# A decoder layer on one core: the gate's weight parts side by side in one stationary operand

## What was changed

The high part of the gate's weights goes to columns 0 to 95 of one stationary tile and the low part to columns 96 to 127 (8 columns of each are not zero). One matmul then gives both parts' products with one part of the tokens, so that a block of channels needs two matmuls (low tokens, high tokens) instead of three; low by low is now in the sum as well. The tokens' turn brings the two halves out as two column groups, and VectorE adds the bias to the low half and then the high half to that, one operation more in the chain. The tile for the raw weights is laid elsewhere in memory, since its former place was over the separate low part.

```diff
+GW = 32
-        gwT, gwT_raw = pair_over("gwT", [P, KD, P])
+        gwT = sb("gwT", [P, KD, P], F32R)
+            gwT_raw = sb("gwT_raw", [P, KD, P], F32, a)
...
-        for weight, came in ((laT, laT_raw), (gwT, gwT_raw)):
-            jobs.append((blocks(came, 0, 0, 1) + blocks(came, 1, 0, 1), weight, None, None))
+        jobs.append((blocks(laT_raw, 0, 0, 1) + blocks(laT_raw, 1, 0, 1), laT, None, None))
+        jobs.append((blocks(gwT_raw, 0, 0, 1) + blocks(gwT_raw, 1, 0, 1), [gwT[:, :, 0:P - GW], gwT[:, :, P - GW:P]], ("gate",), None))
...
+            if at is not None and at[0] == "gate":
+                return turned.rearrange("p (k c) -> p k c", k=KD)[:, :, 0:P - GW]
...
-                for n, w in enumerate((gwT, laT)):
+                for p in (1, 0):
                     for k in range(KD):
-                        ins = product(pe, bank[1][:, n * T:(n + 1) * T], lambda p: w[p][:, k, :],
-                                      lambda p: f_xT[u.slot][p][:, k, :], k == 0, k == KD - 1)
+                        pe.matmul(bank[1][:, 0:T], gwT[:, k, :], f_xT[u.slot][p][:, k, :],
+                                  start=p == 1 and k == 0, stop=p == 0 and k == KD - 1)
+                for k in range(KD):
+                    ins = product(pe, bank[1][:, T:2 * T], lambda p: laT[p][:, k, :],
+                                  lambda p: f_xT[u.slot][p][:, k, :], k == 0, k == KD - 1)
...
+                    if at is not None and at[0] == "gate":
+                        dve.tensor_tensor(dst[1], turned[:, :, 0:GW], hi[:, :, 0:GW], ALU.subtract).then_inc(s_wlo, 1)
+                    elif k is None:
...
-            LINKS = 10
+            LINKS = 11
...
-                link(u, dve.tensor_tensor(f_lg[:, :, :], bank[1][:, 0:TT * P].rearrange("p (i e) -> p i e", i=TT)[:, :, 0:EX],
+                logits = bank[1][:, 0:TT * P].rearrange("p (i e) -> p i e", i=TT)
+                link(u, dve.tensor_tensor(f_lg[:, :, :], logits[:, :, P - GW:P - GW + EX],
                                           gbrow[:, :].rearrange("p (o e) -> p o e", o=1).broadcast_to([P, TT, EX]), ALU.add))
+                link(u, dve.tensor_tensor(f_lg[:, :, :], logits[:, :, 0:EX], f_lg[:, :, :], ALU.add))
```

More of the change, by code:

```diff
@@ L442, in target @@
                 return part[:, at[1]:at[1] + 2, :].rearrange("p a b -> p (a b)")
+            if at[0] == "gate":
+                return part
             if at[0] == "every":
@@ L1555, in low_parts @@
                     turned, hi = from_bank(turned_job(n), blks, at), target(dst[0], at).bitcast(F32)
-                    if k is None:
+                    if at is not None and at[0] == "gate":
+                        dve.tensor_tensor(dst[1], turned[:, :, 0:GW], hi[:, :, 0:GW], ALU.subtract).then_inc(s_wlo, 1)
+                    elif k is None:
                         dve.tensor_tensor(target(dst[1], at), turned, hi, ALU.subtract).then_inc(s_wlo, 1)
```

## The program it belongs to

```python
logits = jnp.einsum('bsd,ed->bse', hidden_states, gate_w) + gate_b     # D = 256, E = 8 experts
scores = jax.nn.softmax(logits, axis=-1)
top_v, top_i = jax.lax.top_k(scores, TOP_K)                            # TOP_K = 2
val_sum = top_v.sum(axis=-1)
for e in range(E):
    count = (top_i == e).sum(axis=-1).astype(hidden_states.dtype)
    gate = count * val_sum
    inter = hidden @ wi.T + bi + (hidden @ lora_A[e].T) @ lora_B[e].T
    out = out + gate[..., None] * (jax.nn.relu(inter) @ wo.T + bo)
```

## Where the time went without the edit

| | |
|---|---|
| time, median of 3 runs | 667.46 us (663.58 to 672.2) |
| time of the profiled execution | 666.16 us |
| its span in the trace | 664.4 us |
| TensorE matmul busy | 613.0 us, 92%, 8338 matmuls |
| TensorE weight load busy | 574.6 us, 86% |
| VectorE busy | 475.5 us, 72%, 1133 instructions |
| ScalarE busy | 386.4 us, 58% |
| GpSimd busy | 370.2 us, 56% |
| mean granted clock of TensorE | 0.987 |

### Its profile

The page is one execution under the profiler, slowest core; times in us unless marked ns, Lnnn a source line. Parts: engine busy times, 40 slices in busy tenths (PEclk is TensorE's granted clock), DMA queues, the critical chain, the costliest instruction groups (busy, mean ns, idle before and its releaser), DMA issues.

```text
span 664.4 us, 21459 instructions
## 1 busy us (share of the span) xinstructions
PE 613.0 (92%) x8338; PEld 574.6 (86%) x8338; DVE 475.5 (72%) x1133; ACT 386.4 (58%) x853; POOL 370.2 (56%) x404
## 2 busy tenths in 40 slices
PE   2988999989896888799999999999999999999997
PEld 2766887878695777799999999999999999999997
DVE  8686678786564657988787677767777777877673
ACT  3573566776655656567578475574564456455432
POOL 5221389895973794776546545445455544643333
PEclk9999999998997799999999999999999999999999
DMA  9653354444544443211202301111001101100000
GB/s 234 171 125 101 80 123 125 110 107 120 152 127 138 131 142 120 72 57 48 73 18 72 120 18 40 35 39 41 17 25 41 39 0 39 39 16 1 17 17 33
DMA packets 79720, 50.27 MB, mean 76 GB/s; under 512 B 23049, under 2 KB 79633, under 8 KB 79633
## 3 DMA queue, kind: packets, MB, share of 16 engines
q1 hardware_dynamic: 79632, 49.07, 26.2%
HBM read 23.88 MB, written 12.58 MB: 55 GB/s over the span
## 4 chain that ended last, share of the span: by engine, by line
PE 63%; DVE 12%; issue 9%; ACT 5%; POOL 4%; SPq 4%; DMA 3%; POOLq 0%; DVEq 0%; ACTq 0%
PE banks L723 50%; PE banks L845 4%; PE banks L776 3%; PE banks L863 2%; POOL f_hT_lo L2092 2%; SPq L593 2%; DMA attn_scratch<-h_wn 1%; ACT L1287 1%; PE banks L881 1%; DVE p_xn L1606 1%; DVE m_hT_lo L1660 1%; SPq L578 1%; ACT m_hT_hi L1293 1%; PE banks L788 1%; ACT m_g L1287 1%
## 5 line engine op out<-in xcount | busy, mean ns | idle before, releaser
L2092 POOL TENSOR_TENSOR f_hT_lo<-f_hs,f_hT_hi 128x512 fp32r<-128x512 f32 x64 | 87.0, 1361 | 112.5 <-ACT f_hT_hi L1400 112.5
L2108 POOL TENSOR_TENSOR h_rh<-h_ms,mhalf 128x16 f32<-128x16 f32 x32 | 94.9, 2971 | 2.4 <-DVE h_wn L1864 1.9
L1831 DVE SCALAR_TENSOR_TENSOR f_hs<-banks,nbic,f_h 128x256 f32<-128x256 f32 x128 | 54.6, 478 | 47.5 <-PE banks L723 47.5
L723 PE MATMUL banks<-woT_hi,f_hT_lo 128*128 128x256 f32 x256 | 74.5, 291 | 0.3 <-POOL f_hT_lo L2092 0.3
L723 PE MATMUL banks<-f_adT_hi,lbT_lo 128*128 128x256 f32 x256 | 72.9, 285 | 0.6 <-DVE f_adT_lo L1819 0.6
L723 PE MATMUL banks<-f_adT_hi,lbT_hi 128*128 128x256 f32 x256 | 71.7, 280 | 0.0
L723 PE MATMUL banks<-f_xT_hi,wiT_lo 128*128 128x256 f32 x256 | 71.6, 280 | 0.0
L723 PE MATMUL banks<-f_adT_lo,lbT_hi 128*128 128x256 f32 x256 | 71.6, 280 | 0.0
L723 PE MATMUL banks<-f_xT_hi,wiT_hi 128*128 128x256 f32 x256 | 71.5, 279 | 0.0
L723 PE MATMUL banks<-f_xT_lo,wiT_hi 128*128 128x256 f32 x256 | 71.5, 279 | 0.0
L723 PE MATMUL banks<-woT_hi,f_hT_hi 128*128 128x256 f32 x256 | 71.1, 278 | 0.0
(11 more groups left out here) (268 smaller groups left out, 1976.2 us busy)
## 6 DMA issues: line engine op xcount, KB each, us to landing
h_qk<-p_qk SPq DMA_DIRECT2D x64, 128.0 KB
xin<-in_x_dram SPq DMA_DIRECT2D x16, 256.0 KB, 2.8
h_v<-p_v SPq DMA_DIRECT2D x128, 32.0 KB
attn_scratch<-h_wn SPq DMA_DIRECT2D x16, 256.0 KB, 2.7
m_w<-attn_scratch SPq DMA_DIRECT2D x16, 256.0 KB, 3.5
m_x<-in_x_dram SPq DMA_DIRECT2D x16, 256.0 KB, 3.1
x_scratch<-m_y SPq DMA_DIRECT2D x16, 256.0 KB, 2.4
c_x<-x_scratch SPq DMA_DIRECT2D x16, 256.0 KB, 2.7
```

Of the source, the lines that this page charges most:

```text
L723: ins = pe.matmul(acc, left(a), right(b), start=first and n == 0, stop=last and n == 2, skip_group_check=skip)
L1831: ins = dve.scalar_tensor_tensor(out=f_hs[:, j % 2, c * T:(c + 1) * T], in0=bank[HB[j]][:, c * T:(c + 1) * T], scalar=nbic[:, f:f + 1], in ...
L2092: pool.tensor_tensor(lo, f_hs[:, j % 2], hi.bitcast(F32), ALU.subtract).then_inc(f_hlo, 1)
L2108: pool.tensor_tensor(h_rh[:, H * i:H * i + H], h_ms[:, H * i:H * i + H], mhalf[:, 0:H], ALU.pow).then_inc(h_rhd, 1)
```

## Timing with the edit

Faster: a run takes 0.55% less time than it did.

| | before | after |
|---|---|---|
| time, median | 666.9 us (663.5 to 672.2) | 663.75 us (658.5 to 667.9) |
| ratio to before, 95% interval | | 0.9945 [0.9919, 0.9971] |
| the profiled execution: time, span | 666.16 us, 664.4 us | 666.03 us, 664.3 us |
| TensorE matmul busy | 613.0 us, 8338 | 607.4 us, 8306 |
| VectorE busy | 475.5 us, 1133 | 489.4 us, 1149 |

The medians differ by 3.15 us, and the interval puts the gain between 1.9 and 5.4 us. The two profiled executions have the same span all the same: the time ahead of the expert layer varies from one profiled execution to the next. From 100 to 250 us the mean granted clock of TensorE was 0.94 before and 0.95 after (1.00 is 2.4 GHz); from 250 us on it was 1.00 in both.

The account below looks back on a forecast made before the run. TensorE was taken to bound the kernel where the change acts; 3.6 us saved on matmuls less 0.4 us for the addition gave 3.2 us of 667.5, so 664.3 us. The range was set mainly by earlier times, 663.6 to 672.2 us.

Parts of the forecast that it names:

- the count of matmuls on a full TensorE: On TensorE, limiting from 320 us on: six gate products per unit become four, saving 0.236 us per unit.
- The price of a matmul: In TensorE's chain of waits: a matmul costs its pace, 0.117 to 0.119 us, not its 281 ns duration.
- The early units: Before 320 us: unit 0's two products about 0.14 us, the other units at half; three early ones some 0.5 us.
- the later ones: Saturated stretch from 320 us on: 13 units at 0.236 us each save 3.1 us.
- The weight loads: On TensorE beside the matmuls: 188 ns each, go along with the matmuls and are no term of their own.
- The addition: VectorE, logits' chain: about 0.2 us per unit, 3 us of VectorE overall; 0.4 us of time from two early units.
- the rest is hidden: Saturated stretch: TensorE waits for none of the added VectorE work, so most of its 3 us is hidden.
- The sum: Whole kernel: 3.6 us less, 0.4 us added, so 3.2 us of 667.5, 0.5%: 664.3 us.
- The strongest way to the other side: Saturated 300 us: shorter program shifts TensorE instructions against their placing, costing 16.5 us, about 681 us; a small chance.

## Review

### Why the prediction was right, and the term that it had too small

**The main cause of the gain is the count of matmuls on a full TensorE.** The change takes two of six matmuls on the gate from each of 16 units. From 320 to 620 us the engine is 98 to 100% busy before and after, so what isn't issued is saved: a unit takes 22.96 us in place of 23.17 us. With two matmuls put back in the changed kernel, and all else of it kept, a unit took 23.17 us again and the kernel 669.5 us, the time of before within the interval (ratio 0.9993 to 1.0078). With eight put in a unit took 23.88 us and the kernel 679.6 us.

**The price of a matmul was the right one.** The forecast took 0.118 us, the pace at which the chain of waits passes them, and not the 281 ns that the row of one matmul shows. With eight matmuls put in they took 0.94 us, 0.118 us each, and with two 0.24 us. On a whole unit it was 0.115 and 0.105 us each, as a later run of 90 matmuls takes 10.54 us with four matmuls on the gate and 10.52 us with six or more. By durations of rows 32 matmuls would have been 9 us; they were 3.4 to 3.5 us, where 3.6 us was forecast. The Trainium skill agrees with the reading: in "TensorE: Matmul & The Clock Gate", the section "Step-by-step: what each phase is for", it says that a matmul's drain overlaps the next one's fill, so that a stream pays only for its columns. This trace agrees on the overlap, with 281 ns of one beside 0.118 us from one to the next at a granted clock of 1.00 (2.4 GHz); by that page's cycle per column, 256 columns would be 0.107 us, an estimate, and the measured pace is a tenth above it.

**The early units were priced too low and the later ones too high.** The forecast counted half of two matmuls in the second and third units, whose chain of waits runs mostly through VectorE, and made some 0.5 us of the first three. From one unit's gate products to the next the matmuls were worth 0.17 to 0.24 us in each of these three, 0.6 to 0.7 us together. The other thirteen were forecast at 3.1 us and gave 2.8 us. The two misses nearly cancel. The forecast also took the chain of waits from 320 us on to be almost nothing but matmuls. That holds from 440 to 610 us; from 320 to 440 us the chain of the kernel before leaves TensorE once in each unit, as from 324.71 to 329.61 us for VectorE and ScalarE, though TensorE itself waits only 2.5 us in five such places.

**The weight loads were no term of their own**, as forecast: 188 ns each beside the matmuls, and eight of them more changed the unit by no more than eight matmuls' pace.

**The addition was mis-sized.** The forecast priced it at 0.2 us in the logits' chain of a unit, 3 us of VectorE in all, and 0.4 us of the time. It costs 0.2 us by itself, but in 13 of the 16 units it moves the subtraction behind it from the end of one GpSimd operation to the start of a longer one, and the median of that subtraction went from 264 to 1305 ns. In those units the chain is longer by 1.2 to 1.3 us. Over the kernel VectorE is busy 13.9 us more (475.5 to 489.4 us), and without the second addition it is back at 474.8 us. Of the time it takes 1.0 to 1.1 us, two to three times the forecast. Some 0.8 us of it lie between the first and the third unit's gate products: 46.5 us before (263.40 to 309.94 us), 47.4 us with the second addition and six matmuls (265.55 to 312.92 us). There VectorE sets the pace: before, the chain of waits is almost all VectorE's from 265.56 to 281.26 us. The first unit, whose subtraction stayed at some 175 ns, lost 0.19 us, and the second, whose subtraction went from 248 to 1289 ns, lost 0.65 us; 0.2 us had been forecast for each of two early units.

**That the rest is hidden held, but not everywhere.** A unit in the saturated stretch takes 22.96 us with one addition and 22.95 us with ten, since TensorE has other units' products to do while the chain runs. At the ends it hasn't: with ten additions the first three units and the last two lost the time, 4.8 us of the 5.0 us that the trace shows, and the kernel ran 0.9% longer than the changed one.

**The sum.** Behind the first gate product the change brought 3.4 to 3.5 us and cost 1.0 to 1.1 us, 2.4 us net in the traces; forecast were 3.6 less 0.4, 3.2 us. The medians' 3.15 us sits on the forecast, but with an interval from 1.9 to 5.4 us it can't tell the two sums apart; that it comes so close is luck. The stretch ahead of the gate differs by up to 6.7 us between the executions that were profiled (263.1 to 269.8 us), more than the whole effect. The granted clock was 0.92 to 0.97 in it from 100 to 250 us, and in the two longest ones below 1.00 in the first 100 us too (0.98 and 0.95); that the clock is the whole difference wasn't shown. A difference of that size is enough to hide the effect, so a single pair of times could have shown either sign.

**The strongest way to the other side did not come.** It was that the shorter program would shift TensorE's instructions against the placing set at the start and cost the engine up to 16.5 us. TensorE waits no more than before from 320 us on (2.4 us after, 2.5 us before, for the same producer). All that could be put down to it is the 0.02 us of the run of 90 matmuls, some 0.3 us over 16 units, an estimate; its cause wasn't tried.

### What to carry to other kernels

Where an engine is full, price what a change takes from it by the pace of the stretch, a run's length over its count, and not by the duration of a row; and judge a small gain by the distance from unit to unit in the trace, since the rest of the kernel can vary by more than the gain. Before adding a small operation to a chain that is hidden, look at what runs on the neighbouring engine when the operations behind it would start, and at the first and last units, where nothing hides the chain.

### What the runs showed of the hardware that was not expected

A VectorE operation of 16 elements per partition, the subtraction of the maximum, took 1305 ns when it started 0.02 us behind the start of a GpSimd operation of 1.30 us, and ended 0.03 us behind that one's end. The start decides: in the kernel with ten additions it starts later against the same work, at 529.94 us inside another GpSimd operation, and ends with that one:

```profile
529.94 0.33 DVE L1773 TENSOR_TENSOR f_sh<-f_lg,f_mx 128x16 f32<-128x16 f32 x1
...
529.50 1.44 POOL L2091 TENSOR_TENSOR c_x<-c_x,bvrow 128x256 f32<-128x256 f32 x2
```

It lasts to 530.27 us, and the first of the two GpSimd operations, 0.74 us long, to 530.24 us. In the six traces the subtraction runs 96 times. In 88 of them a GpSimd operation on 256 or 512 elements per partition was running, and the subtraction ended 28 to 35 ns behind it. In two, at the end of the kernel with ten additions, none was running, and it took 175 ns. In the last two units the subtraction had started inside a GpSimd operation of 1.29 us before the change too (1145 and 965 ns); there the addition took away as much of the wait as it cost (937 and 762 ns).

Six cases, the first unit of each kernel, go the other way: a GpSimd power of 16 elements per partition was running, 2.9 us in the trace, and the subtraction took 174 to 177 ns (in the kernel before the power starts at 268.17 us and lasts 2.92 us, and the subtraction starts at 268.34 us). So a running GpSimd operation alone doesn't hold VectorE; what sets this one apart wasn't tried.

The additions, one of whose inputs lies in a bank, kept 161 to 176 ns in all 160 cases of that kernel, also beside the 1.30 us operation that ran then. The search for the maximum, with one input in SBUF, kept 169 to 171 ns in all six. The trace counts the wait as VectorE's busy time, so no view of waits names it. The Trainium skill has the mechanism: "SBUF — State Buffer", section "SBUF: two separate sides", says that VectorE operations with two inputs in SBUF, and GpSimd operations that read SBUF, share a pair of ports under an exclusive lock, and that whoever starts second is blocked for the whole of the other's instruction. These traces agree in the 88 cases: the subtraction reads two tiles in SBUF and was held, to 1305 ns; the additions and the maximum read one and were not. They differ in the six beside the power, whose two inputs lie in SBUF too, and there the measured 174 to 177 ns decide. That the port is what held it was read from the traces and not tried by a run of its own.
